# Order of scores, values and queries at the start of the second attention layer

## What was changed

On TensorE the second duo's scores come ahead of the third values instead of behind them, and the third and fourth query come behind the transposes of the first and of the second duo instead of ahead of the third duo's scores. On ScalarE the second query's split comes behind the first two exponentials. On VectorE the masks of the second duo come ahead of the second query's low parts and the third values. No instruction is added or taken away.

```diff
@@ TensorE
             l1_scores(0)
             l1_queries(1)
+            l1_scores(1)
             l1_values(2)
-            l1_scores(1)
             l1_values(3)
-            l1_queries(2)
-            l1_queries(3)
             for d in range(DUOS):
                 if d + 2 < DUOS:
                     l1_scores(d + 2)
                 l1_transposes(2 * d)
                 l1_transposes(2 * d + 1)
+                if d < 2:
+                    l1_queries(d + 2)
                 if d % 2 == 0 and d > 0:
                     n = d // 2 - 1
                     l1_pv(n)
@@ ScalarE
             l1_k_high(2)
             l1_k_high(3)
-            l1_q_high(1)
             l1_exp(0)
             l1_exp(1)
+            l1_q_high(1)
@@ VectorE
             l1_mask(0)
             l1_mask(1)
+            l1_mask(2)
+            l1_mask(3)
             l1_q_low(1)
             l1_values(2)
-            l1_mask(2)
-            l1_mask(3)
             l1_values(3)
```

## What the kernel has to compute

```python
def _L1_attn_ref(hidden_states, w_attn, b_attn, w_proj, b_proj):
    qkv = hidden_states @ w_attn + b_attn
    q, k, v = jnp.split(qkv, 3, axis=-1)      # each then (B, S, 32, 16)
    ...
    scores = jnp.einsum('bqhd,bkhd->bhqk', q, k) * SCALE
    bias = slopes[:, None, None] * rel[None, :, :]
    scores = jnp.where(causal[None, None], scores + bias[None], -jnp.inf)
    attn = jax.nn.softmax(scores, axis=-1)
    out = jnp.einsum('bhqk,bkhd->bqhd', attn, v).reshape(B, S, HIDDEN)
    return out @ w_proj + b_proj
```

## The kernel as it stood

| | |
|---|---|
| time, median of 3 runs | 549.07 us (548.58 to 550.55) |
| the profiled execution's own time | 550.37 us |
| its span on the slowest core (core 2) | 548.4 us |
| spans of the 8 cores | 542.1 to 548.4 us |
| mean granted TensorE clock of the cores | 0.967 (core 2) to 0.985 |
| PE busy on core 2 | 507.4 us (93%) |
| DVE busy | 419.6 us (77%) |
| ACT busy | 297.4 us (54%) |
| POOL busy | 327.0 us (60%) |

### Its profile

How to read it: one execution, slowest core, us unless ns; L and a number is a source line. 1 busy time by engine, 2 the same in 40 slices (tenths; PEclk the granted TensorE clock), 3 DMA queues, 4 the chain that set the end, 5 groups by cost and what they waited for, 6 DMA issues and landing times.

```text
span 548.4 us, 9632 instructions; the slowest of 8 cores (542.1 to 548.4 us)
## 1 busy us (share of the span) xinstructions
PE 507.4 (93%) x3304; PEld 429.0 (78%) x3304; DVE 419.6 (77%) x879; ACT 297.4 (54%) x803; POOL 327.0 (60%) x490
## 2 busy tenths in 40 slices
PE   7799798998999999899899899879999999999893
PEld 6588787886887888788788788767998986777672
DVE  2568867987987986986986987757978549888685
ACT  3467656655755755655755665641212348887420
POOL 0659998998965954972941950894965849211010
PEclk8789898999999999999999999979999998999998
DMA  7265132313221120320220220133031313000001
GB/s 149 95 153 172 59 102 74 112 59 108 85 96 37 62 96 1 96 69 30 76 78 1 78 78 0 48 107 97 2 124 50 112 64 114 4 1 4 1 0 38
DMA packets 13007, 37.45 MB, mean 68 GB/s; under 512 B 1824, under 2 KB 2080, under 8 KB 12832
## 3 DMA queue, kind: packets, MB, share of 16 engines
q1 hardware_dynamic: 12960, 36.85, 21.8%
HBM read 36.32 MB, written 0.52 MB: 67 GB/s over the span
## 4 chain that ended last, share of the span: by engine, by line
PE 71%; DVE 15%; ACT 8%; issue 3%; DMA 2%; SPq 0%; DVEq 0%; ACTq 0%
PE bank L522 19%; PE bank L524 18%; PE bank L523 18%; PE bank L891 4%; PE bank L877 3%; ACT work L1080 3%; PE bank L917 2%; DMA stage<-in_w_q 2%; PE bank L676 2%; ACT pT_hl L1080 2%; DVE work L1427 1%; DVE work L1426 1%; DVE q_hl L1399 1%; ACT q_hl L1080 1%; DVE work L1424 1%
## 5 line engine op out<-in xcount | busy, mean ns | idle before, releaser
L428 POOL CAST wq_h<-stage 128x256 fp32r<-128x256 f32 x92 | 48.9, 532 | 82.9 <-PE bank L524 72.3
L1080 ACT ACTIVATE work<-bank 64x512 f32<-64x512 f32 (+3 forms) x105 | 60.7, 579 | 48.1 <-PE bank L524 38.7
L430 POOL TENSOR_TENSOR wo_l<-stage,wo_h 128x256 fp32r<-128x256 f32 x96 | 78.6, 818 | 7.7
L430 POOL TENSOR_TENSOR wq_l<-stage,wq_h 128x256 fp32r<-128x256 f32 x92 | 76.6, 833 | 7.4
L522 PE MATMUL bank<-xT_h,wq_h 128*128 128x512 f32 (+1 forms) x200 | 73.8, 369 | 0.8 <-DVE wq_l L1399 0.8
L524 PE MATMUL bank<-xT_h,wq_l 128*128 128x512 f32 (+1 forms) x200 | 71.9, 359 | 0.0
L523 PE MATMUL bank<-xT_l,wq_h 128*128 128x512 f32 (+1 forms) x200 | 71.9, 359 | 0.0
L522 PE MATMUL bank<-wo_h,aT_h 128*128 128x512 f32 x152 | 61.5, 404 | 0.4 <-DVE aT_l L1399 0.4
L428 POOL CAST wo_h<-stage 128x256 fp32r<-128x256 f32 x96 | 57.1, 595 | 6.9 <-PE bank L524 6.9
L523 PE MATMUL bank<-wo_l,aT_h 128*128 128x512 f32 x152 | 60.1, 395 | 0.0
L524 PE MATMUL bank<-wo_h,aT_l 128*128 128x512 f32 x152 | 60.0, 395 | 0.0
(11 more groups left out here) (165 smaller groups left out, 1429.1 us busy)
## 6 DMA issues: line engine op xcount, KB each, us to landing
stage<-in_w_o SPq DMA_DIRECT2D x16, 512.0 KB, 3.5
stage<-in_w_q SPq DMA_DIRECT2D x14, 512.0 KB, 3.6
stage<-in_w_kv SPq DMA_DIRECT2D x16, 256.0 KB, 2.7
stage<-in_w_down SPq DMA_DIRECT2D x4, 512.0 KB, 3.5
probs<-in_xT SPq DMA_DIRECT2D x4, 256.0 KB, 6.5
stage<-in_w_q SPq DMA_DIRECT2D x4, 256.0 KB, 8.9
xn<-in_x SPq DMA_DIRECT2D x1, 1024.0 KB, 9.2
stage<-in_w_up0a SPq DMA_DIRECT2D x2, 512.0 KB, 4.9
```

What stands on the lines that cost most here:

```text
L428: nc.gpsimd.tensor_copy(w_h[key][:, piece], raw).then_inc(s_high, 1)
L430: last = nc.gpsimd.tensor_tensor(w_l[key][:, piece], raw, word(w_h[key][:, piece]), ALU.subtract)
L1080: return nc.scalar.activation(dst, src, ACT.Copy)
```

## Timing with the edit

Change in run time: -0.43%.

| | before | after |
|---|---|---|
| median of 20 executions each, on one chip | 549.49 us | 547.14 us |
| ratio after / before (95% interval) | | 0.9957 (0.9942 to 0.9972) |
| span of the profiled execution, slowest core | 548.4 us | 548.1 us |
| spans of the 8 cores in it | 542.1 to 548.4 us | 540.0 to 548.1 us |

The change makes the kernel 0.43% faster, 2.4 us. The forecast was 546.8 us, 2.3 us less than before. In some executions (four of the 20 after) the cores of a die ran at a lower granted clock and took longer; the medians are over all 20, the ratio leaves such executions out.

The account below looks back on a forecast made before the run. TensorE was taken to set the pace; 1.29 (wait) + 0.59 + 0.86 (clock) = 2.7 us, less 0.4 for returning waits, leaves 2.3 us: 549.07 to about 546.8 us, between 545.2 and 549.2 us.

Parts of the forecast that it names:

- What bounds the stretch: Second attention layer's start: TensorE sets the pace, with one own wait, 1.29 us ahead of the fifth and sixth transposes.
- Why VectorE was late: Ahead of the fifth transposes: VectorE idles 3.22 us for third scores, then runs masks, two low-part query splits and copies unbroken.
- The wait, 1.29 us: TensorE's wait for VectorE's copy ahead of the fifth and sixth transposes should all but vanish, saving 1.29 us.
- The clock, 0.59 + 0.86 us: Behind the wait, at 1.2 GHz: transposes took 0.59 us more, first value products 0.86 us more; both counted as gain.
- Short waits that return, 0.4 us: About 0.4 us of gain lost, as VectorE still has the fourth query's split ahead of the next mask and copy.
- The other side, engines stalled behind queries: ScalarE and VectorE wait for moved queries: two 1.3 us stalls plus lowered clock, about 550.5 us; slower by over 0.5%: 0.08.

## Afterwards

### Why the prediction was right, and which of its terms was mis-sized

The kernel takes 547.14 us where it took 549.49, ratio 0.9957 (0.9942 to 0.9972). The main cause: with the third and fourth query behind the first transposes, TensorE no longer waits 1.29 us for VectorE's copy at the fifth unit's transposes. With that move alone the ratio is 0.9937 (0.9915 to 0.9958) and the time from the first scores to the end falls on every core to 106.4 to 106.8 us, as after the whole change. With the rest of the change alone the ratio is 0.9993 (0.9974 to 1.0013), and 108.2 us or more stay.

- **What bounds the stretch.** The prediction took TensorE as the engine that sets the pace, with one wait of its own. Right: from the first scores to the end a core at full clock took 108.0 to 108.4 us before and 106.4 to 106.8 after, and from 470 to 500 us TensorE of the slowest core is busy 29.99 of 30 us, so the earlier start reaches the end.
- **Why VectorE was late.** The prediction gave two links: the late scores of the third duo, and behind them on VectorE, in one unbroken run with the copies, the low parts of two queries. Both links are needed, though ahead of the copies that were late stood the third query's low parts only (1.5 us), not the fourth's. With the low parts of both taken to later duos and the scores as late as before, the wait vanished too and the ratio was 0.9967 (0.9947 to 0.9986). The change takes the other link away: the third duo's masks come 2.9 us earlier, and the low parts may stay.
- **The wait, 1.29 us.** Right, and a little short. On four of the five cores at full clock the gain is 1.8 us at the seventh duo's scores: 1.4 us at the start of the fifth unit's transposes (16.7 us behind the first scores where it was 18.1), 0.14 because the fifth and sixth unit's transposes took 1.09 us where they had taken 1.23, the sixth unit's being held up by the second copy, and about 0.2 in the seventh and eighth unit's transposes, which had been held up as well. On the other one that last part was missing and the gain is 1.6 us.
- **The clock, 0.59 + 0.86 us: this term was mis-sized.** The prediction took the longer transposes (1.68 us where 1.09 is usual) and value products (1.94 where 1.08 is) behind the wait for the cost of the lowered clock. They were read from the slowest core of one trace and booked in full. First, 0.14 of the 0.59 is the hold-up by the second copy, which cores at full clock had as well. Second, the lowered clock is no fixed companion of the wait: it followed on three of eight cores in that trace, on one of eight in a second trace of the same kernel, and on none of eight with only the second scores and their masks moved ahead, which is 4 of 24 cores with the wait. It followed on none of 32 cores in four kernels whose wait was gone or filled with work. Third, it is paid in part with time that would be waited away anyhow. On the slowest core TensorE lost 1.55 us to it (0.45 in the fifth and sixth unit's transposes, 0.85 in the value products, 0.25 in the next scores), but by then the copies were further on, and it got through the next two duos 0.24 and 0.42 us faster than on a core at full clock, which leaves 0.89 us; to the end the cores with the lowered clock were 0.8 to 1.1 us later. So it is worth about 0.9 us on a core that has it and nothing on the others, 20 of 24.
- **Short waits that return, 0.4 us.** The prediction expected them from VectorE, which has the fourth query's low parts ahead of its next mask and copy. None came from there. TensorE waits 0.28 us on all cores for ScalarE's copy at the ninth unit's transposes, and the kernel before had 0.35 us in the same place at full clock, so this term was nothing.
- **The other side, engines stalled behind queries.** The prediction's way to a slower kernel was ScalarE and VectorE waiting in order for the moved queries. One such stall came, VectorE idle 1.18 us for the third query's high part, but ahead of its need: its copies still began 15.4 us behind the first scores, and TensorE, busy, reached the fifth transposes 16.7 us behind them.

So the sum came out right in part by luck. It was 1.3 us for the wait, 1.45 for the clock, less 0.4. On a core with the lowered clock it was in truth 1.8, 0.8 to 0.9 and nothing, about 2.6 us; on a core without it 1.8 us or less. The slowest core was one with the lowered clock in both traces of the kernel before, but a kernel with the same wait also ran with none. The median fell by 2.4 us, between the two; how often the slowest core is a lowered one over many executions is not measured. With the queries moved alone the mean span over all cores fell by 2.2 us (545.0 to 542.8, standard error of the difference 0.30), and the mean granted clock of all cores rose from 0.9765 to 0.9786 (standard error 0.0004 each). The latter may hold more of this clock than 4 of 24 cores suggest; but in the traces most of what lowers that mean lies ahead of the changed stretch, so it does not give the share.

That a wait here can bring the lowered clock is shown by making it longer: with a second wait of 2 us right behind it all eight cores fell to 1.2 GHz, and the time from the first scores to the end grew by 2.7 to 10.3 us; how much of that is the clock and how much the added wait is not parted. What decides whether a core falls at 1.29 us stays open. The Trainium skill, in "TensorE: Matmul & The Clock Gate", section "What's actually happening", says that the clock's default state is the lowered one and that activity releases it, at a point that varies from run to run. That point is a different thing from what varied here, whether a core fell at all (4 of 24). And where the Trainium skill has activity release the clock, one core of the kernel with the second wait stayed at 0.50 for 18 us while TensorE was busy in all of them.

### What to carry to other kernels

Look in the list of an engine that is behind for what need not be there yet, and in the list of the engine ahead of it for what keeps its input back; either one cured the same wait here (ratios 0.9967 and 0.9937), and moving the second scores and their masks ahead, which brought none of the late copies forward, gave nothing (0.9993). Measure such a change on every core from a fixed instruction to the end, as the cores at full clock agree there within about 0.5 us where their spans differ by 8. Book a lowered clock behind a wait as a chance, not as a term, and take off the waits behind it that it swallows.

### What the runs showed of the hardware

A wait of 1.3 us on TensorE left the granted clock at full level on 20 of 24 cores and put it at 0.50 for 3.4 us on 4 (on the slowest core before, from 457.94 to 461.35 us). Two waits of 1.3 and 2.0 us, one right behind the other, came with 0.50 on 8 of 8 cores, on five of them for 10 us and more though TensorE was busy again. Two 128x512 additions of VectorE on fp32 in SBUF, one waiting for the other, took 1.95 us, where its masks and copies of that size take 0.68 each. GpSimd was busy in most of that stretch (1.86 of 1.94 us on core 3), but in all of the copy just ahead of it too, which took 0.68; the masks and copies read PSUM, the additions only SBUF. Which of these is the cause was not tried.
